# A third PSUM bank for query-major scores, and outputs transposed in the bank that accumulated them

### What does this kernel compute?

```python
x = x + 0.5 * _L0_ffn_ref(_layernorm(x), ...)      # router, 8 experts, top 2
x = x + _L0_attn_ref(_layernorm(x), ...)           # 16 heads, causal, latent keys
x = x + 0.5 * _L0_ffn_ref(_layernorm(x), ...)
x = x + 0.5 * _L1_ffn_ref(_layernorm(x), ...)      # token mixing
x = x + _L1_attn_ref(_layernorm(x), ...)
x = x + 0.5 * _L1_ffn_ref(_layernorm(x), ...)

q = (x @ Wq.T + bq).reshape(B, T, H, D)            # k and v likewise
scores = jnp.einsum('bqhd,bkhd->bhqk', q, k) * attn_scale[0]
scores = jnp.where(mask[None, None], -jnp.inf, scores)
attn = jax.nn.softmax(scores, axis=-1)
out = jnp.einsum('bhqk,bkhd->bqhd', attn, v).reshape(B, T, C)
```

### Which lines change?

The query-major scores get three banks, one for each block of a head (`A0 + b`), so that TensorE waits for the maximum of the block three before, not two before. Key-major scores move to banks 3 and 4, side work to 5 and 6, the weighed values to 7. The outputs are transposed into the bank of the weighed values itself, after ScalarE has copied it out, and the next unit's weighing waits until VectorE has normalised them. ScalarE's copy, the transposes and the division each come one place earlier. The rows of maxima become a step of the side work, with a bank of its ring.

```diff
-        NORM_AT = TURN_AT + 1
-        AHEAD = (TURN_AT - MAX_AT) // UNIT
+        NORM_AT = TURN_AT
...
-            return NH * a + NH - UNIT + NORM_AT
+            return NH * a + NH - UNIT + NORM_AT + 1
...
+        for u in range(UNITS):
+            ticks[UNIT * u + MAX_AT, NB - 1].append(("rows", u))
...
-        FILLS = ("turn", "h1", "h2", "lg", "lgt", "pos", "xd", "f1", "f2", "eo", "comb", "ck", "cr", "cv", "q", "k", "v", "ya", "o")
+        FILLS = ("rows", "turn", "h1", "h2", "lg", "lgt", "pos", "xd", "f1", "f2", "eo", "comb", "ck", "cr", "cv", "q", "k", "v", "ya", "o")
...
-        A0, B0, PV, TB, S0 = 0, 2, 6, 7, 4
+        A0, B0, PV, S0 = 0, 3, 7, 5
...
-        max_rows_ps = ps[0:NPART * UNIT, TB * BANK:TB * BANK + T // 2].bitcast(BF16)
+        def max_rows_ps(u):
+
+            b = room("rows", u)
+            return ps[0:NPART * UNIT, b * BANK:b * BANK + T // 2].bitcast(BF16)
...
                 def take_outputs(u):
                     act.wait_ge(pv_mm, NB * (u + 1))
-                    if u:
-                        act.wait_ge(yt_mm, u)
...
                 def max_rows(u):
-                    act.wait_ge(mt_mm, u + 1)
+                    act.wait_ge(*full("rows", u))
                     if u:
                         act.wait_ge(max_in[(u - 1) % 2], 16 * ((u - 1) // 2 + 1))
-                    act.activation(mrow[:, :], max_rows_ps, ACT.Copy).then_inc(mt_sb, 1)
+                    act.activation(mrow[:, :], max_rows_ps(u), ACT.Copy).then_inc(taken[nth["rows", u] % 2], 1)
...
-                    if n is not None and b == NB - 1:
-                        if (u := starts(n, MAX_AT)) is not None:
-                            max_rows(u)
+                    if n is not None and b == 1:
                         if (u := starts(n, TAKE_AT)) is not None:
                             take_outputs(u)
...
-                        v = bank(A0 + score_bank(k, b), at, at + size)
+                        v = bank(A0 + b, at, at + size)
...
                     dve.wait_ge(yt_mm, u + 1)
-                    o = bank(TB).rearrange("p (t j c) -> p t j c", t=NT, j=UNIT)
+                    o = bank(PV).rearrange("p (t j c) -> p t j c", t=NT, j=UNIT)
...
-                        if b == 0 and (u := starts(n, NORM_AT)) is not None:
+                        if b == NB - 1 and (u := starts(n, NORM_AT)) is not None:
                             normalize(u)
...
-                    if f >= 2:
-                        pe.wait_ge(sq_use, f - 1)
+                    if f >= NB:
+                        pe.wait_ge(sq_use, f - NB + 1)
                     for qt, _, size, at in BANKS[b]:
-                        ins = mm(bank(A0 + f % 2, at, at + size), qrep[0:ROWS_S, r, h, qt * P:(qt + 1) * P],
+                        ins = mm(bank(A0 + b, at, at + size), qrep[0:ROWS_S, r, h, qt * P:(qt + 1) * P],
                                  krep[0:ROWS_S, r, h, 0:size])
...
                     if b == 0 and u:
-                        pe.wait_ge(pv_sb, u)
+                        pe.wait_ge(y_sb, u)
...
                 def max_rows(u):
                     pe.wait_ge(max_parts, u + 1)
-                    if u > AHEAD:
-                        pe.wait_ge(y_sb, u - AHEAD)
+                    claim("rows", u)
...
                 def outputs(u):
                     pe.wait_ge(pv_sb, u + 1)
-                    pe.wait_ge(mt_sb, min(u + AHEAD + 1, UNITS))
-                    if u:
-                        pe.wait_ge(y_sb, u)
...
-                        ins = pe.transpose(bank(TB, t * P, (t + 1) * P), pvs[:, of * P:(of + 1) * P], ident[:, :])
+                        ins = pe.transpose(bank(PV, t * P, (t + 1) * P), pvs[:, of * P:(of + 1) * P], ident[:, :])
...
-                    if n is not None and b == NB - 1:
-                        if (u := starts(n, MAX_AT)) is not None:
-                            max_rows(u)
                         if (u := starts(n, TURN_AT)) is not None:
                             outputs(u)
```

More of the change, by code:

```diff
@@ L327, in _ @@
                     dve.memset(free[:, 0:SC * ROW], 0.0).then_inc(zeros, 1)
-                    dve.memset(bank(6), 0.0)
+                    dve.memset(bank(7), 0.0)
                     dve.memset(half[:, :], -0.5)
@@ L529, in macaron @@
         MOST = 100
-        FIRST, LAST = -LEAD, HEADS + NORM_AT + UNIT
+        FIRST, LAST = -LEAD, HEADS + NORM_AT + UNIT + 1
         ticks = {(n, b): [] for n in range(FIRST, LAST + 1) for b in range(NB)}
@@ L659, in macaron @@
         max_parts = sem("max_parts")
-        mt_mm = sem("mt_mm")
-        mt_sb = sem("mt_sb")
         max_in = sem_ring("max_in", 2)
@@ L689, in score_bank @@
             return (NB * k + b) % 2
+        assert NB == B0 - A0
         def width(b):
@@ L752, in _ @@
                         r, h = rep_of(UNIT * u)
-                        sp.wait_ge(mt_sb, u + 1)
+                        sp.wait_ge(*took("rows", u))
                         sp.dma_start(qrep[ROWS_S:ROWS_E, r, h:h + UNIT, :], mrow[:, :]).then_inc(max_in[u % 2], 16)
@@ L781, in split_max @@
                     if u >= 2:
-                        pool.wait_ge(mt_mm, u - 1)
+                        pool.wait_ge(*full("rows", u - 2))
                     top_m, r, part = qmax[:, u % 2, :, :], qmr[:, u % 2, :, :], qmp[:, u % 2, :, :, :]
@@ L929, in _ @@
                         "ck": mix_keys, "cr": mix_gates,
+                        "rows": max_rows,
                         "ya": lambda a: copy_step(yt[:, :], bank(room("ya", a)), "ya", a)}
@@ L1346, in max_rows @@
                     pe.wait_ge(max_parts, u + 1)
-                    if u > AHEAD:
-                        pe.wait_ge(y_sb, u - AHEAD)
+                    claim("rows", u)
                     for t in range(NT):
-                        ins = pe.transpose(max_rows_ps[:, t * P:(t + 1) * P], qmp[:, u % 2, t, :, :].rearrange("p i j -> p (i j)"),
+                        ins = pe.transpose(max_rows_ps(u)[:, t * P:(t + 1) * P], qmp[:, u % 2, t, :, :].rearrange("p i j -> p (i j)"),
                                            ident_b[:, :])
-                    ins.then_inc(mt_mm, 1)
+                    ins.then_inc(filled[nth["rows", u] % 2], 1)
                 def outputs(u):
                     pe.wait_ge(pv_sb, u + 1)
-                    pe.wait_ge(mt_sb, min(u + AHEAD + 1, UNITS))
-                    if u:
-                        pe.wait_ge(y_sb, u)
                     for t in range(NT):
                         of = NT - 1 - t if layer_of(UNIT * u // NH) else t
-                        ins = pe.transpose(bank(TB, t * P, (t + 1) * P), pvs[:, of * P:(of + 1) * P], ident[:, :])
+                        ins = pe.transpose(bank(PV, t * P, (t + 1) * P), pvs[:, of * P:(of + 1) * P], ident[:, :])
                     ins.then_inc(yt_mm, 1)
@@ L1366, in _ @@
                         "comb": combined, "q": queries, "k": keys, "v": values, "ya": attended, "o": projected,
-                        "ck": mix_keys, "cr": mix_gates, "cv": mix_values}
+                        "ck": mix_keys, "cr": mix_gates, "cv": mix_values, "rows": max_rows}
                 for n, b, steps in plan:
```

### What does the profiler show before the change?

One profiled execution on the slowest core, in us unless ns is written; L12 is line 12 of the kernel. 1 busy time (PEld: TensorE's weight loads), 2 busy tenths in 40 slices (PEclk: granted clock), 3 DMA queues, 4 the chain that ended last, 5 costly groups with the idle time before them and its releaser, 6 DMA issues.

```text
span 1543.5 us, 25566 instructions
## 1 busy us (share of the span) xinstructions
PE 1325.0 (86%) x8280; PEld 746.9 (48%) x8280; DVE 930.4 (60%) x3688; ACT 711.6 (46%) x1491; POOL 561.5 (36%) x1287
## 2 busy tenths in 40 slices
PE   1878869999999989899999989799889798887885
PEld 1336534744475447544574347444655365443442
DVE  6113255775577556755756556854767477786772
ACT  1222224554455444444545444554546364555553
POOL 1122123443354335334434334434434333344331
PEclk9988878998999999899999999999999899988888
DMA  7000112111021102020212102020211112022000
GB/s 222 19 26 6 44 51 64 39 61 35 24 79 38 58 14 90 7 85 8 61 40 62 36 22 79 11 83 6 65 35 56 43 31 63 22 77 81 18 16 14
DMA packets 49194, 72.97 MB, mean 47 GB/s; under 512 B 7113, under 2 KB 40796, under 8 KB 44454
## 3 DMA queue, kind: packets, MB, share of 16 engines
q1 hardware_dynamic: 41398, 61.72, 13.2%
q10 hardware_dynamic: 3568, 6.22, 1.3%
q0 software_dynamic: 4096, 3.40, 0.8%
HBM read 51.76 MB, written 24.36 MB: 49 GB/s over the span
## 4 chain that ended last, share of the span: by engine, by line
PE 63%; DVE 22%; issue 5%; DMA 3%; ACT 2%; POOL 2%; SPq 1%; POOLq 0%; DVEq 0%; ACTq 0%
PE ps L1160 58%; DVE ps L1126 7%; DVE xn L974 2%; DVE stats L959 2%; PE ps L1172 2%; DMA krep<-k_out 2%; PE ps L1361 1%; DVE dispt L1089 1%; DVE qmax L1126 1%; DVE mv L962 1%; PE ps L1350 1%; POOL sent L768 1%; DVE x L1100 1%; DMA k_out<-kparts 1%; DVE dispt L1097 1%
## 5 line engine op out<-in xcount | busy, mean ns | idle before, releaser
L1126 DVE CUSTOM_DVE_ANT_0 ps<-ps,mask 128x512 f32<-128x512 f32 (+3 forms) x1024 | 487.7, 509 | 303.0 <-PE ps L1160 299.3
L905 ACT ACTIVATE prob<-ps 128x384 f32<-128x384 f32 (+1 forms) x768 | 396.7, 526 | 377.9 <-PE ps L1160 373.2
L799 POOL TENSOR_SCALAR_AFFINE_SELECT prob<-prob 128x128 f32<-128x128 f32 (+1 forms) x768 | 269.9, 357 | 607.8 <-ACT prob L905 603.7
L1160 PE MATMUL ps<-krep,qrep 96*128 96x512 bf16 (+3 forms) x1024 | 285.8, 321 | 91.6 <-DVE qmax L1126 73.6
L1160 PE MATMUL ps<-qrep,krep 99*128 99x512 bf16 (+3 forms) x1024 | 281.5, 317 | 3.8 <-ACT prob L905 3.1
L1160 PEld LDWEIGHTS ps<-krep,qrep 96*128 96x128 bf16 x1024 | 96.7, 100 | 338.7 <-DVE qmax L1126 207.1
L1160 PE MATMUL ps<-dispt,rw_sb 128*128 128x512 f32 x480 | 218.0, 600 | 2.5 <-ACT dispt L834 2.5
L1160 PE MATMUL ps<-prob,vaug 128*9 128x512 f32 (+3 forms) x2048 | 183.3, 454 | 0.0
L768 POOL DMA_INDIRECT sent<-xn,to_row x128 | 127.8, 998 | 89.7 <-DVE to_row L1027 49.8
L1126 DVE DVE_READ_ACCUMULATOR2_ANT qmax<- 128x1 f32 x1024 | 143.5, 140 | 0.0
L1160 PEld LDWEIGHTS ps<-dispt,rw_sb 128*128 128x128 f32 x480 | 90.3, 192 | 100.9 <-issue 95.2
(11 more groups left out here) (163 smaller groups left out, 1497.9 us busy)
## 6 DMA issues: line engine op xcount, KB each, us to landing
qrep<-q_out SPq DMA_DIRECT2D x96, 192.0 KB
krep<-k_out SPq DMA_DIRECT2D x96, 192.0 KB
q_out<-qparts SPq DMA_DIRECT2D x16, 384.0 KB, 2.5
k_out<-kparts SPq DMA_DIRECT2D x16, 384.0 KB, 2.5
dispt<-sent SPq DMA_DIRECT2D x16, 342.5 KB, 3.2
ew_sb<-L_ffn_eW ACTq DMA_DIRECT2D x1, 2048.0 KB, 13.5
x<-L_attn_x SPq DMA_DIRECT2D x8, 256.0 KB, 5.2
sent<-xn,to_row POOLq DMA_INDIRECT x128
```

The costliest lines, as they stand in the source:

```text
L799: pool.affine_select(out=v, in_=v, compare_op=ALU.is_ge, fill=0.0, base=0, pattern=blocks_of + [[1, P]], channel_multiplier=-1).then_inc(c ...
L905: act.activation(prob[:, k % PRING, PROB_AT[b]:PROB_TO[b]], bank(B0 + score_bank(k, b), 0, width(b)), ACT.Exp).then_inc(ex, 1)
L1126: ins = dve.tensor_tensor_reduce(out=v, in0=v, in1=mask[:, T - size:T], scale=1.0, scalar=LOWEST, op0=ALU.add, op1=ALU.max, accum_out=qmax ...
L1160: return pe.matmul(o, left, right, start=start, stop=stop, skip_group_check=True)
```

### How fast was the old version?

| | before |
|---|---|
| median of 3 executions | 1547.34 us (1545.16 to 1548.03) |
| the profiled execution's own time | 1545.28 us |
| its span | 1543.5 us |
| granted TensorE clock, mean | 0.924 |
| TensorE matmul busy | 1325.0 us (86%) |
| VectorE busy | 930.4 us (60%) |
| ScalarE busy | 711.6 us (46%) |
| GpSimd busy | 561.5 us (36%) |
| chain that ended last | TensorE 63%, VectorE 22%, issue 5%, DMA 3% |

### What did the forecast say?

The prediction took TensorE to bound the attention stage. From 1547 us it took 37 us of waits and 6 us of clock and added 6 us for the side ring: 1510 us, range 1488 to 1534 us.

### Did it help?

New time over old: 0.9897, so faster.

| | before | after |
|---|---|---|
| median, on the same chip | 1546.25 us (4 runs) | 1528.98 us (4 runs, 1527.46 to 1534.69) |
| ratio to before, 95% interval | | 0.9897 [0.9866, 0.9928] |
| the profiled execution's own time | 1545.28 us | 1529.62 us |
| its span | 1543.5 us | 1527.9 us |
| granted TensorE clock, mean | 0.924 | 0.931 |

The kernel is faster by 17 us, 1.0%, where 37 us were forecast. Of the 15.6 us between the two spans, 8.6 us are TensorE's matmuls taking less time and 7.0 us are less idle time.

A forecast was written before the change was run, and what follows sets the result against it.

The forecast's parts named there:

- The prediction's frame: Attention stage: TensorE is the bound, busy about 182 of each 200 us, interrupted most by 73.6 us of waits for maxima.
- 6 us of clock: TensorE's clock: fewer and shorter stalls spare part of the stretches at the lower clock, estimated at 6 us gained.
- 6 us lost: Side ring: rows of maxima claim a bank, so later side products wait for ScalarE's copy; 6 us, about 0.1 us each.
- I take half of the 73.6 us: Query-major scores: the third bank removes half of TensorE's 73.6 us of waits for the maxima, 37 us gained.
- that way for one of the three: TensorE's other remaining waits, 15.3 us for the chosen experts, are reached sooner and grow; no separate size given.
- the prediction had 0: Outputs transposed in place: the next accumulation's wait for normalisation precedes a maximum TensorE already waited for, so it costs 0.
- The way to a slower kernel: Third bank gives back only 20 us, 64 row steps hold TensorE 37 us: about 1564 us; chance of slower 0.04.

### Why was the prediction wrong by half?

The prediction's frame held. TensorE bounds the attention stream, its wait for the maxima was the largest one, and one more bank cut it from 73.6 to 31.3 us. The kernel got faster by 17 us (ratio 0.9897), inside the range of 1488 to 1534 us, but less than half of the forecast 37 us. Three terms were added up: 37 us of waits and 6 us of clock gained, 6 us lost.

**The step that failed is "I take half of the 73.6 us".** It was an even guess, not worked out from rows. With the whole change kept and only TensorE's wait put back to the maximum of the block two before, the kernel took 1.0057 of the time before; so the lead alone is worth 25 us by the ratios (0.9897 for 1.0057), where 43 us were forecast (37 and 6). The spans of these two kernels' traces, from different sets of executions, are 30.1 us apart. Between them the waits for the maxima differ by 49.2 us (80.5 and 31.3), but TensorE's idle time only by 18.9 us (230.4 and 211.5), which is what stands against the 37. 30 us came back, and 24.0 us of them can be named: the transposes of normalised tokens (31.6 to 43.6 us), the products on the chosen experts (16.0 to 23.9) and on the mixing's inputs (10.3 to 14.4). The prediction named that way for one of the three, at 15.3 us, and left the other two out of its rows though the same view listed them, at 30.9 and 9.3 us. **This is the main cause of the small gain: TensorE runs one block further ahead and meets the next result that VectorE owes it, which no bank of scores can bring sooner.**

The same was seen in two more pairs of kernels that differ in the lead alone: one with VectorE's maxima cut to at most 256 keys, one with the transposes and the products on the chosen experts one place later. From without the lead to with it:

| pair | worth by the ratios | waits for maxima, us | three other waits, us | idle, us | matmul busy, us | mean clock |
|---|---|---|---|---|---|---|
| the change | 25 us | 80.5 to 31.3 | 57.9 to 81.9 | 230.4 to 211.5 | 1327.6 to 1316.4 | 0.925 to 0.931 |
| short maxima | 29 us | 68.9 to 25.6 | 55.3 to 79.6 | 214.7 to 205.8 | 1321.0 to 1291.8 | 0.928 to 0.951 |
| steps one place later | 40 us | 96.8 to 45.5 | 42.8 to 56.8 | 241.2 to 227.8 | 1345.6 to 1311.1 | 0.911 to 0.939 |

In each, 43 to 51 us of waits for the maxima go and only 9 to 19 us of idle time. With full and with short maxima the three other waits grow by the same 24 us, though about 94 us of VectorE's work are gone: they follow the lead, not the total of VectorE's work. Where the lead was worth more, with the later steps, it was not because less of the waiting came back: idle time fell by 13.4 us only, and matmul time, at the higher clock, by 34.5 us. Still open is what these waits consist of (of the 81.9 us after the change, 27.4 lie in the first 270 us of the run): VectorE's queue in its bursts (in the one that was followed, around 700 us, it is busy 8.42 of 9.09 us, and 7.53 of 7.94 us with the short maxima) or the latency of each chain (statistics, reciprocal root and application of a norm; logits, search and choice of a router). No run took the side work itself out of the burst.

**The clock: the mechanism was right and its term too small, 6 us.** Between the two kernels that differ in the lead alone, TensorE's busy time fell by 11.2 us for the same 8280 matmuls (clock 0.925 and 0.931); those of 512 columns in the query-major scores took 400 ns on average with the lead, 408 without it. In the two other pairs the clock gave more than the idle time did, 29.2 and 34.5 us; the mean clock of every execution bears that out (0.928 to 0.936 without the lead and 0.946 to 0.953 with it for short maxima, 0.911 to 0.916 and 0.931 to 0.939 for the later steps). Why it gave only 11.2 us in the change itself isn't settled. But the clock also worked against the change inside a burst of VectorE's work. In the one around 700 us that the prediction cited, where VectorE works through a router's steps, a norm and several maxima, the clock falls all the same after TensorE has waited for the chosen experts (1.66 us after the change, 1.58 before); 1.36 us of idle time was spared behind that, and only 0.69 us of it was left, since the freed work ran at 1.2 GHz. With short maxima the clock held 1.00 over the same 51 matmuls, and they were done in 7.94 us for 9.09 though TensorE idled more, 1.94 for 0.55 us. Of the 30.3 us by which that kernel's span is shorter, 24.6 are matmul time. The Trainium skill, page "TensorE: Matmul & The Clock Gate", section "A second HAM failure mode: psum-queue depth-cycling", tells of a kernel in which short idle stretches between groups of matmuls, as PSUM banks are cycled, make the clock go back and forth between its two levels; this case's traces agree in that short idle stretches go with such falls: no single wait ahead of or in the burst was above 1.66 us, and the clock was 0.50 to 0.56 for some microseconds after it. What TensorE idled for here were VectorE's results.

**The costs: 6 us forecast, 9 us measured** (ratio 1.0057 [1.0033, 1.0081] with the lead taken away), so the size was near, but its place was only half right. The side ring was charged with all of it. With the rows of maxima in a bank of their own, and no lead, the ratio was 1.0028 [1.001, 1.0047]: outputs turned in place, with the new order of steps, cost about 4 us, where the prediction had 0. Its argument was that the normalisation stands ahead of a maximum that TensorE waited for anyway. That holds for the new wait of the next accumulation (2.3 us for `y` after the change). But the term left out that VectorE, in its order, waits there itself for TensorE's transposes of the outputs, and the maxima behind stand with it: 45.8 us in all in the kernel before, 57.3 us with the change less the lead, 59.3 us with the rows in their own bank too. Whether that is the 4 us wasn't tried alone.

**The way to a slower kernel** was to be a third bank that gave back only 20 us, against a hold of 37 us by ScalarE's copies in the side ring. By the two ratios the ring costs between nothing and 9 us; that way was far off.

### What carries over to other kernels?

One more buffer between two engines that work through their lists in order removes the wait at that buffer, but gives back only what is left after the consumer's next debt is met: before counting on a wait, list all of the same engine pair's waits (here 73.6, 30.9, 15.3 and 9.3 us), and take a share of the large one that leaves room for the others to grow (here 49.2 us less waiting left 18.9 us less idle time). Where the clock falls after short idle stretches, count idle time and busy time apart for the same instructions: the kernel that stalls least isn't always through first, and of three pairs that differ in the lead alone, two gained more by the clock than by idle time. To price a change made of several parts, put back the one wait that carries the gain: here that showed a gain of 25 us with a cost of 9 us inside a net 17 us, and that cost may still be had.

### What did the runs show of the hardware?

The granted clock can fall to its lower level around short waits. In the kernel before the longest wait around 700 us was 1.58 us: TensorE was busy 1.55 of the 3.14 us that end with its wait for the chosen experts, and the clock fell about 2 us later; with short maxima it was busy 2.09 us in the 3.14 us that end with the same wait, 1.05 us long there, and the clock stayed at 1.00. The two stretches have the same length, not the same instructions; first before, then with short maxima:

```profile
700.15:703.29 3.14, 1.55 (x13) 0.72 (x10) 2.83 (x18) 1.64 (x5) 0.99 (x3) 1.00 0.02 5
...
705.00:707.00 2.00, 1.15 (x6) 0.39 (x4) 1.90 (x13) 1.48 (x4) 0.29 (x1) 0.60 0.00 0
```

```profile
685.87:689.01 3.14, 2.09 (x25) 0.98 (x18) 2.76 (x23) 1.64 (x5) 0.81 (x3) 1.00 0.02 5
```

These two alone don't tell what decides it: with short maxima TensorE was busy 2.45 of the 4 us from 691 to 695 us and the clock stayed at 1.00, and in the kernel before it was busy 2.41 of the 4 us from 701 to 705 us and the clock fell within half a microsecond after.

With the lead, 95 us of work taken from VectorE (60% busy, then 55%) went with 24.6 us less time in TensorE's own matmuls; without the lead it was 6.6 us.
